# A two-layer decoder on one core: cross attention reordered and re-shared between the engines, and the expert weights split elsewhere and partly later

**Trace summary.** One profiled execution on the slowest core, in us unless ns is written; L12 is line 12 of the kernel. 1 busy time (PEld: TensorE's weight loads), 2 busy tenths in 40 slices (PEclk: granted clock), 3 DMA queues, 4 the chain that ended last, 5 costly groups with the idle time before them and its releaser, 6 DMA issues. The chain is left out here.

```text
span 2694.3 us, 60801 instructions
## 1 busy us (share of the span) xinstructions
PE 1991.6 (74%) x21300; PEld 1616.6 (60%) x21301; DVE 1712.0 (64%) x3064; ACT 1201.4 (45%) x2008; POOL 1305.5 (48%) x1172
## 2 busy tenths in 40 slices
PE   6877748787730399999999999567668788601785
PEld 4555535665520299999999999456546566401674
DVE  5999947888859744433444433466648888677554
ACT  4666625555523144444444444344335555320353
POOL 5777734545438245554555554321145544350574
PEclk8899959989855599999999999779879988755898
DMA  2111010000037123332223332300010000070220
GB/s 69 38 40 39 32 51 9 12 12 12 5 110 253 31 41 50 49 51 48 47 48 49 50 51 48 67 26 0 0 40 13 12 12 8 21 232 0 66 69 24
DMA packets 98853, 123.54 MB, mean 46 GB/s; under 512 B 10877, under 2 KB 87296, under 8 KB 98753
## 3 DMA queue, kind: packets, MB, share of 16 engines
q0 software_dynamic: 31680, 48.25, 9.9%
q1 hardware_dynamic: 58272, 64.75, 7.7%
q10 hardware_dynamic: 8800, 9.18, 1.0%
HBM read 77.56 MB, written 42.21 MB: 44 GB/s over the span
## 5 line engine op out<-in xcount | busy, mean ns | idle before, releaser
L1714 POOL DMA_INDIRECT x_kept<-L_y,L_token x142 | 251.2, 1769 | 354.1 <-DVE L_gate L1829 168.1
L1823 DVE TENSOR_TENSOR L_hT_lo<-L_h,L_hT_hi 128x512 f16<-128x512 f32 x330 | 228.6, 693 | 226.5 <-ACT L_hT_hi L1789 226.5
L244 PE MATMUL L_YB<-L_down_hi,L_hT_hi 128*128 x1320 | 360.8, 273 | 15.5 <-DVE L_r L1848 14.1
L244 PE MATMUL L_HB<-L_xT_hi,L_up_hi 128*128 128x256 f16 x1320 | 361.8, 274 | 11.0 <-DVE L_xT_lo L1817 11.0
L245 PE MATMUL L_HB<-L_xT_lo,L_up_hi 128*128 128x256 f16 x1320 | 361.6, 274 | 0.0
L246 PE MATMUL L_HB<-L_xT_hi,L_up_lo 128*128 128x256 f16 x1320 | 361.6, 274 | 0.0
L245 PE MATMUL L_YB<-L_down_lo,L_hT_hi 128*128 x1320 | 360.6, 273 | 0.0
L246 PE MATMUL L_YB<-L_down_hi,L_hT_lo 128*128 x1320 | 360.5, 273 | 0.0
L1684 POOL DMA_INDIRECT L_rows<-gated_rows,L_token x188 | 188.4, 1002 | 187.1 <-SPq L1622 130.5
L1779 ACT ACTIVATE L_xT_hi<-L_XB 128x512 f16<-128x512 f32 x94 | 56.4, 600 | 469.9 <-PE L_XB L1733 323.4
L1788 ACT ACTIVATE L_h<-L_HB 128x512 f32<-128x512 f32 x330 | 196.5, 596 | 99.9 <-PE L_HB L246 90.5
(11 more groups left out here) (451 smaller groups left out, 6245.4 us busy)
## 6 DMA issues: line engine op xcount, KB each, us to landing
gated_rows<-L_x ACTq DMA_DIRECT2D x2, 4224.0 KB, 17.2
x_kept<-L_x SPq DMA_DIRECT2D x2, 4096.0 KB, 14.6
r_raw<-in_L_ffn_up_w SPq DMA_DIRECT2D x16, 512.0 KB, 4.1
r_raw<-in_L_ffn_down_w SPq DMA_DIRECT2D x16, 512.0 KB, 4.0
r_raw<-in_L_ffn_W SPq DMA_DIRECT2D x16, 512.0 KB, 4.1
ga_xt<-in_xT SPq DMA_DIRECT2D x16, 256.0 KB, 2.9
ga_xb<-in_x SPq DMA_DIRECT2D x16, 256.0 KB, 2.8
L_x<-ga_xn SPq DMA_DIRECT2D x16, 256.0 KB, 2.5
```

What stands on the lines that cost most here:

```text
L244: pe.matmul(out, s_hi, m_hi, start=start, stop=False)
L1714: pool.indirect_dma_start(x_rows, token(s, t), y[s % RING][:, t, :], None, compute_op=ALU.add).then_inc(added, 16)
L1823: dve.tensor_tensor(hT[u % 2].lo[:, 2 * g:2 * g + 2, :], h32[g % 2][:], high, ALU.subtract)\
```

**Old kernel.**

| what | before |
|---|---|
| time, median of 3 | 2693.53 us (2693.46 to 2693.73) |
| profiled execution: its time, its span | 2696.06 us, 2694.3 us |
| TensorE, VectorE, ScalarE, GpSimd busy | 74%, 64%, 45%, 48% of the span |
| cross attention, first layer: maxima start to end | 400.1 to 750.9 us |
| cross attention, second layer: last maximum starts | 2329.7 us |
| 440 to 720 us (inside the first): TensorE, VectorE, ScalarE busy | 223.2, 233.1, 148.2 us of 280 |
| VectorE from the first router's first operation to its last | 789.3 to 924.9 us |
| 820 to 920 us: granted TensorE clock | 0.50 (1.2 GHz) |
| second layer's experts, 2540 to 2640 us: granted TensorE clock | 1.00 (2.4 GHz) |

**Reference program.**

```python
def cross(query, context, Wq, bq, Wk, bk, Wv, bv, Wo, bo):      # 16 heads of 16
    q, k, v = (split_heads(t @ W.T + b) for t, W, b in ((query, Wq, bq), (context, Wk, bk), (context, Wv, bv)))
    attn = softmax(einsum('bhqd,bhkd->bhqk', q, k) / sqrt(16))
    return einsum('bhqk,bhkd->bhqd', attn, v).merged @ Wo.T + bo
x = layernorm(x + cross(x, ctx, ...))

def experts_0(x, router_w, up_w, down_w):                       # 8 experts, width 1024, 4 of them for each token
    p = softmax(x @ router_w); w, idx = top_k(p, 4); w = w / sum(w)
    return sum over the 4 of w * (gelu(x @ up_w[e]) @ down_w[e])

def experts_1(x, Wg, W1, W2):                                   # 8 experts, width 512, one for each token
    return p[chosen] * (gelu(x @ W1[chosen]) @ W2[chosen])
```

**Modification.** In cross attention, the four masked copies of the high half of q go from VectorE to ScalarE, the application of the norm goes from VectorE to ScalarE (with a shift that GpSimd works out), the store of the normed rows goes from a ScalarE copy to a DMA, and the tail of a pair runs one step later. The two maxima of a block get other VectorE work between them, and TensorE has values and projections between the scores of a block and the subtraction of its maximum. In the first layer's router, the low halves of the expert weights are made by TensorE (identity times raw minus high) and read out by ScalarE, in place of GpSimd; the weights of the last three of eight experts are cut in the first three tiles of the experts themselves, by ScalarE and VectorE. In the experts, ScalarE applies the norm behind the next tile's gelu, and VectorE works out the shift behind the next tile's low halves.

```diff
+def over_pairs_late(eng, step):
+
+    for p in range(4):
+        step(p, p // 2, p % 2, p, 2)
+    with eng.Fori(0, (NP - 6) // 2) as i:
+        step(2 * i + 4, i + 2, 0, 3, 2)
+        step(2 * i + 5, i + 2, 1, 3, 2)
+    step(NP - 2, NP // 2 - 1, 0, 3, 1)
+    step(NP - 1, NP // 2 - 1, 1, 3, 0)
...
                     load(p + 2, k + 1, u)
+                if before >= 2:
+                    tail_send_x(sp, mem, tl, p - 2)
...
+                if before:
+                    prob_lo(pool, p - 1, 3, low_odd)
+                v_lo(p, u)
+                if more:
+                    ct_lo(p + 1, 1 - u)
                 if more:
                     after(pool, q_low, 2 * p + 4)
+                if before >= 2:
+                    tail_shift(pool, mem, tl, p - 2)
+                if more:
+                    split_q(p + 1, 1 - u)
                 prob_lo(pool, p, 1, low_odd)
-                if more:
-                    split_q(p + 1, 1 - u)
-                if before:
-                    tail_rstd(pool, mem, tl, p - 1)
-                prob_lo(pool, p, 3, low_odd)
-                if more:
-                    after(pool, tl.r_done, p)
-                    add_bias(p + 1, 1 - u)
-                    v_lo(p + 1, 1 - u)
-                if more >= 2:
-                    ct_lo(p + 2, u)
+                after(pool, tl.r_done, p - 1)
+                add_bias(p, u)
...
             def q_hi(p):
                 after(act, q_done, p + 1)
-                after(act, heads_high, p)
+                after(act, heads_high, HG * p)
+                after(act, q_low, 2 * p)
                 for m in range(DB):
                     act.activation(q_cut.hi[:, m, :], MP[:, m, :], ACT.Identity, bias=b_q[:, m:m + 1])\
                         .then_inc(q_high, 1)
+
+            def split_q(p, u, heads):
+                after(act, q_high, 2 * p + 2)
+                for h in heads:
+                    act.activation(q_heads[u].hi[:, h, :, :], q_cut.hi[:], ACT.Copy,
+                                   scale=mem.half_mask[:, h:h + 1]).then_inc(heads_high, 1)
...
+                if before:
+                    exp(p - 1, 3)
+                v_hi(p, u)
+                if before >= 3:
+                    tail_xT_high(act, mem, tl, p - 3, MT[:])
                 if more:
                     q_hi(p + 1)
                 exp(p, 0)
                 if before >= 2:
-                    tail_copy_x(act, mem, tl, p - 2)
-                    tail_xT_high(act, mem, tl, p - 2, MT[:])
+                    tail_apply_act(act, tl, p - 2)
+                if more:
+                    k_hi(p + 1, 1 - u)
                 exp(p, 1)
-                if more:
-                    k_hi(p + 1, 1 - u)
                 if before:
                     ctxT_hi(p - 1)
+                if more:
+                    split_q(p + 1, 1 - u, (0, 1))
                 exp(p, 2)
-                exp(p, 3)
-                if more:
-                    v_hi(p + 1, 1 - u)
+                if more:
+                    split_q(p + 1, 1 - u, (2, 3))
                 if more >= 2:
...
-                mask_heads(dve, mem.half_mask, q_heads[u].hi, q_cut.hi, heads_high)
...
+                after(dve, tl.xn_done, 2 * p)
                 tail_residual(dve, tl, p, MT[:], xb[u][:])
-                tail_stats(dve, tl, p, tl.r)
             def step(p, k, u, before, more):
-                maximum(p, 0)
+                maximum(p, 0, 0)
                 if before >= 2:
-                    tail_apply(dve, tl, p - 2, tl.r, tl.x_stored)
+                    residual(p - 2, u)
+                maximum(p, 0, 1)
+                if before >= 2:
+                    tail_stats(dve, tl, p - 2, tl.r)
+                if before >= 3:
+                    tail_xT_low(dve, mem, tl, p - 3, MT[:])
+                maximum(p, 1, 0)
                 if more:
                     split_q(p + 1, 1 - u)
-                maximum(p, 1)
+                maximum(p, 1, 1)
+                prob_lo(dve, p, 0, low_even)
                 if before:
                     normalize(p - 1, 1)
-                prob_lo(dve, p, 0, low_even)
-                if before >= 2:
-                    tail_xT_low(dve, mem, tl, p - 2, MT[:])
-                maximum(p, 2)
+                maximum(p, 2, 0)
                 if more:
                     k_lo(p + 1, 1 - u)
+                maximum(p, 2, 1)
                 if before:
                     ctxT_lo(p - 1)
+                maximum(p, 3, 0)
+                if more:
+                    add_bv(p + 1)
+                maximum(p, 3, 1)
+                prob_lo(dve, p, 2, low_even)
                 normalize(p, 0)
-                maximum(p, 3)
-                prob_lo(dve, p, 2, low_even)
-                if more:
-                    add_bv(p + 1)
-                if before:
-                    residual(p - 1, 1 - u)
...
+            def turn_x(p):
+                after(pe, tl.r_done, p + 2 if not isinstance(p, int) else min(p + 2, NP))
+                after(pe, tl.xT_low, p)
+                tail_transpose(pe, mem, tl, p, MT)
+
+            def all_scores(p, n, u):
                 first_scores(p, n, u, 0)
                 scores(p, n, u)
                 first_scores(p, n, u, 1)
             def step(p, k, u, before, more):
-                both_scores(p, 0, u)
+                all_scores(p, 0, u)
+                if before:
+                    values(p - 1, 2, 1 - u)
+                if before >= 3:
+                    turn_x(p - 3)
                 if more:
                     proj_q(p + 1)
                 subtract_maximum(p, 0)
+                all_scores(p, 1, u)
                 if before:
                     values(p - 1, 3, 1 - u)
-                if before >= 2:
-                    tail_transpose(pe, mem, tl, p - 2, MT)
-                first_scores(p, 1, u, 0)
-                scores(p, 1, u)
                 if more:
                     proj_k(p + 1, 1 - u)
-                first_scores(p, 1, u, 1)
                 subtract_maximum(p, 1)
-                both_scores(p, 2, u)
+                all_scores(p, 2, u)
                 values(p, 0, u)
                 if before:
                     transpose_ctx(p - 1)
+                if more:
+                    proj_v(p + 1, 1 - u)
                 subtract_maximum(p, 2)
+                all_scores(p, 3, u)
                 values(p, 1, u)
-                both_scores(p, 3, u)
-                if more:
-                    proj_v(p + 1, 1 - u)
                 if before:
                     output(p - 1)
                 subtract_maximum(p, 3)
-                values(p, 2, u)
...
+        self.early = len(self.jobs) if late_experts is None else len(self.jobs) // E * (E - late_experts)
...
+LATE = 3
...
+            between(g)
...
+        def rest_of(pe, n):
+
+            cut, source, e, blocks, size = jobs[n]
+            pe.wait_ge(cut_high, n + 1)
+            after(pe, rest_read, n - 1)
+            for h in range(2):
+                bank = REST[(2 * n + h) % 4]
+                pe.matmul(bank, mem.ident, half(n, blocks_of_raw(n), h), start=True, stop=False)
+                last = pe.matmul(bank, minus[:], half(n, cut.hi[:, e, blocks, :], h), start=False, stop=True)
+            last.then_inc(rest_done, 1)
+
+        def rest_to_low(act, n):
+            cut, source, e, blocks, size = jobs[n]
+            act.wait_ge(rest_done, n + 1)
+            for h in range(2):
+                last = act.activation(half(n, cut.lo[:, e, blocks, :], h), REST[(2 * n + h) % 4], ACT.Copy)
+            last.then_inc(rest_read, 1)
...
-            for n in range(len(jobs)):
-                cut_lo(pool, n)
+            if not on_tensor:
+                for n in range(len(jobs)):
+                    cut_lo(pool, n)
         @block.tensor
         def _(pe):
-            rest["tensor"](pe)
+            if on_tensor:
+                pe.wait_ge(minus_ready, 1)
+            rest["tensor"](pe, lambda n: rest_of(pe, n))
         @block.scalar
         def _(act):
             rest["scalar"](act)
+            if on_tensor:
+                act.activation(minus[:], mem.ident16[:], ACT.Copy, scale=-1.0).then_inc(minus_ready, 1)
             for n, (cut, source, e, blocks, size) in enumerate(jobs):
                 act.wait_ge(raw_loaded[n % RAWS], 16 * (n // RAWS + 1))
                 act.activation(cut.hi[:, e, blocks, :], blocks_of_raw(n), ACT.Copy).then_inc(cut_high, 1)
-                if n == min(len(jobs), 21) - 1:
+                if on_tensor and n:
+                    rest_to_low(act, n - 1)
+                if n == min(len(jobs), 14) - 1:
                     act.wait_ge(gates_ready, 1)
                     act.dma_start(x_gates, mem.x[:]).then_inc(gates_stored, 16)
+            if on_tensor:
+                rest_to_low(act, len(jobs) - 1)
...
-    def tensor(pe):
+    def tensor(pe, piece):
+        pieces = 4 * (E - LATE)
+        first = 8
+        for n in range(first):
+            piece(n)
```

(117 more changed lines are left out.)

11 lines of the change are left out of this document (6 added, 5 removed).

**Estimate beforehand.** Each of three stages had its own bound, TensorE becoming that of cross attention. Savings of 86 us there, 28 us in the first router and 14 us in the second layer's experts sum to 128 us: 2565 us, range 2520 to 2622.

**Outcome.** The edit saved 8.0% of the run time.

The changed kernel took 2479.17 us (median of 4, 2473.72 to 2482.81), the kernel before 2693.49 us in the same set: a ratio of 0.9205 (95% interval 0.9186 to 0.9224), 214 us less. The forecast was 2565 us with 2520 to 2622 us: the direction held, the size did not. The profiled execution has a span of 2479.1 us (2694.3 us before).

The account below looks back on a forecast made before the run.

Parts of the forecast that it names:

- the three stages: Cross attention, the first router and the second layer's experts, each with another bound: 86, 28 and 14 us forecast.
- the relief of VectorE: Cross attention: masked copies (27.4 us, 2.2 a pair) and the norm's application (35.0 us, 2.8 a pair) leave VectorE.
- VectorE falls to about 13.6 us a pair, ScalarE gains some 3 us: Cross attention: VectorE's work a pair drops from 18.6 us to about 13.6; ScalarE's rises some 3 us on 11.9.
- TensorE becomes the bound: Cross attention: neither engine was full before; with VectorE at about 13.6 us, TensorE's 17.9 us a pair limits.
- A pair at 19.5 us, not 17.9, since one set of banks still links the projections: Cross attention: a pair goes from 22.4 to 19.5 us, 2.9 us saved times 32 pairs, 92 us.
- Less some 6 us for the later tail: Cross attention: the tail one step later costs some 6 us at both ends, taken off the 92 us.
- The relief's price: Cross attention: VectorE time credited for moved work, 2.8 us a pair for the norm, 2.2 for the masks.
- The first router, 28 us net: First layer: VectorE's 136 us chain shortens 35 to 50 us with GpSimd idle; TensorE's pieces and late cuts leave 28 us.
- The second layer's experts, 14 us: TensorE's waits of 8.6 and 7.3 us in 100 us for halves and residuals mostly vanish over 23 tiles: 14 us.
- The rival, ScalarE's queue making the masked copies late: Cross attention: ScalarE's 3 us add to all 32 pairs, maxima gain nothing; about 2745 us, chance of slower 0.04.

**Why the prediction was too small.**

Forecast were 128 us less; measured are 214 us. The direction and the three stages held. Cross attention (86 us forecast, 160 us measured) and the second layer's experts (14 and 27 us) were each sized at half.

**The main cause.** Of the 214 us, 160 us come from cross attention, and there from the new orders of TensorE and VectorE together: the values and projections that TensorE has between a block's second first scores and the subtraction of its maximum cover the time in which VectorE finishes other work and that maximum. TensorE's wait for maxima ahead of first scores fell from 28.0 us in 280 us to 1.5 us in 200 us. With both orders put back and the relief of VectorE kept, the kernel took 2635.2 us, and the maxima spread over 349.6 us as before the change (350.8 us; 270.0 us with it). From there TensorE's new order alone made it 2551.4 us, VectorE's alone 2683.8 us, and both 2479.2 us. The relief of VectorE counts only in the new orders: with the masked copies and the norm back on VectorE and the orders kept, the kernel took 2562.4 us, 83 us more. In that trace TensorE's one long wait of a pair, 2.3 us, follows the application of the norm, which there stood ahead of a block's first maximum, and none follows the masks, which stood between two maxima. How much of the 83 us is this place and how much the load itself was not taken apart.

**"VectorE falls to about 13.6 us a pair, ScalarE gains some 3 us": right.** Measured were 13.9 us and 14.5 us, 2.6 us more than before.

**"TensorE becomes the bound": right.** It is busy 191.5 of 200 us. (The idle times behind this step were read slightly high: of TensorE's 28.6 us 28.0 were for a maximum, and of VectorE's 30.8 us 28.9 for scores.)

**"A pair at 19.5 us, not 17.9, since one set of banks still links the projections": the step that failed.** A pair took 17.2 us. Two things were mis-sized in it. First, 1.6 us were set down for remaining waits; TensorE's idle time was 0.7 us a pair (200 - 191.5 = 8.5 us in 11.6 pairs), and the bank of the projections is 1.6 us of it in the whole 200 us. Second, the 17.9 us of TensorE's work had been counted at a granted clock of 0.94 on average; without the waits the clock was 1.00 in 440 to 640 us, and the matmuls of a pair took 16.5 us. These 2.3 us, 32 times, are the 74 us that the forecast of this stage lacks. The clock alone is not the gain: with only VectorE's order put back it was granted 0.99, TensorE's work was about 16.1 us a pair, and the kernel still took 2551.4 us.

**"Less some 6 us for the later tail": no such cost.** From the last maximum to the logits, the first layer took 32.9 us before and 32.3 us after. By luck the 6 us come out in the sum all the same: over all pairs of both layers a pair gained 5.0 us on average, not the 5.2 us between the two stretches from which 22.4 and 17.2 us were read.

**The relief's price was read off stretched operations.** 2.8 and 2.2 us a pair for the norm and the masks were VectorE's busy time in a stretch in which GpSimd worked beside it. Half of the masks there ran with no GpSimd operation beside them and took 0.34 us each; the mean was 0.59 us. In the run that gave both items back to VectorE at other places, an application took 0.78 us in place of 1.38 us and a mask 0.35 us. That run still cost 83 us: TensorE waited 23.7 us in 200 us for maxima, at a granted clock of 0.91.

**The first router, 28 us net: right in sum.** The chain lost 40.9 us, within the 35 to 50 us forecast, in spite of a wait of 12.7 us for a count that TensorE made behind weight pieces. (TensorE was not at half clock throughout: 0.96 was granted in 720 to 740 us, while it made them.) The stretch after it, with the late cuts, took 13.5 us longer, which the prediction had not sized by itself. In it, the longest wait for first rows grew from 7.8 to 10.7 us, a wait of 6.0 us is new, and the first expert rows to be scaled by their gates came 32.4 us behind the router in place of 27.5 us; the rest of the 13.5 us was not tracked down.

**The second layer's experts, 14 us: mis-sized.** TensorE's waits for halves and residuals, 15.9 us in 100 us, fell to 4.2 us, and a tile went from 7.08 to 5.87 us; the stage gave 27.1 us. The forecast gave back only about half of the wait without a row that spoke for the other half. Over 22 tiles TensorE's idle time fell by 19.8 us, and the busy time of the same 1112 matmuls, a term that the sum did not have, by 6.8 us.

**The rival, ScalarE's queue making the masked copies late:** those copies cost 743 ns each on ScalarE, but in 440 to 640 us only weight loads of TensorE waited for them, 1.4 us in all.

Left open: how much ScalarE's and GpSimd's new orders and the later tail add once the other two orders are there, and what each change in the router and the experts gives. They were not put back one by one.

**What to carry to other kernels.**

When two engines pass one bank back and forth, taking work off one of them may give nothing by itself (here some 4 us of 160): the hand-over has to be covered on the other engine, with work put between its request and its next need. The two queues have to be fitted to each other: TensorE's new order alone took this kernel from 2635.2 to 2551.4 us, VectorE's alone to 2683.8 us with cross attention slower than before the change, both to 2479.2 us. A bound read from an engine that keeps waiting is too high where its clock is granted in part: take its work at the clock that rows of an undisturbed stretch show. And when a stage's bound changes hands, size the gain from the waits that disappear, down to the new bound, unless a row shows what will keep them.

**What the runs showed of the hardware.**

The same VectorE operation took very different times, and the long ones ran beside GpSimd. Four operations a pair were added to VectorE in cross attention, 128x512 with both inputs and the output in SBUF, each between the two maxima of a block. They took 0.68 us at the shortest and 2.43 us at the longest, in one kernel:

```profile
L1018 DVE TENSOR_TENSOR L0x_extra_out<-L0x_extra_in x64: 677/688/2429, 397.6 to 700.3; 128x512 f32<-128x512 f32 x64
```

Of these 64 in the first layer, 14 ran with no GpSimd operation at the same time and took 0.68 to 0.69 us; every one over 0.7 us ran beside one. Two of them, the first with GpSimd idle, and GpSimd's work beside the second:

```profile
500.41 0.69 DVE L1018 TENSOR_TENSOR L0x_extra_out<-L0x_extra_in 128x512 f32<-128x512 f32 x1
...
509.29 2.14 DVE L1018 TENSOR_TENSOR L0x_extra_out<-L0x_extra_in 128x512 f32<-128x512 f32 x1
```

```profile
508.75 2.13 POOL L876 TENSOR_TENSOR L0x_probc_lo<-L0x_prob,L0x_probc_hi 128x1024 f16<-128x1024 f32 x1 [3.88 <-ACT L0x_probc_hi L965]
510.84 1.57 POOL L895 TENSOR_TENSOR L0x_v_lo<-L0x_v,L0x_v_hi 128x512 f16<-128x512 f32 x1
```

The maxima, reductions that read PSUM, stayed within 0.68 and 0.69 us in the same stage of the changed kernel, though GpSimd was busy 140 of 200 us:

```profile
L1018 DVE TENSOR_REDUCE L0x_neg_max<-L0x_A x128: 677/691/694, 399.9 to 669.9; 128x4 f16<-128x512 f32 x128
```

The Trainium skill, "SBUF — State Buffer", section "Who interferes with whom", states that VectorE shares one pair of SBUF ports with GpSimd, that a VectorE instruction with two SBUF inputs contends with a GpSimd instruction that reads SBUF, and that `tensor_reduce` on trn2 never does. The rows above agree with that; the input of the maxima lies in PSUM, so they do not show the rule for a reduction that reads SBUF. The first router's eight operations, 11.34 us beside GpSimd and 2.2 us with it idle, are `tensor_scalar` with one tensor input, which the same section of the Trainium skill names among the operations that can contend when they run in a mode with both port pairs; which mode they ran in, no run here shows. For the reader of a profile it means that such an operation's busy time can hold time in which it was blocked.

TensorE's granted clock, a mix of its two levels of 1.2 and 2.4 GHz over such a stretch, did not simply go with its busy time in 440 to 640 us, inside the first cross attention: 1.00 in the changed kernel with 191.5 us busy and 0.89 with both orders put back and 161.1 us busy, but 0.91 with VectorE's load put back and 174.5 us busy against 0.99 with VectorE's order put back and 166.1 us busy. In the last two the idle time lay differently. With the load put back it came as one wait of 2.3 us in every pair, and the clock fell to 1.2 GHz behind each of the nine in these 200 us. With VectorE's order put back it lay in some thirty pieces, all but one shorter than 1.3 us, and the clock fell once, behind the one of 2.0 us. No run varied the length of the waits alone.
